# Attention steps of a fused kernel: three pieces of work around the first query logits change place

## The edit

In steps with a pair p - 2 (2 to 15), the last of the four context products comes behind the first query logits and their maxima instead of ahead of them, its copy to kctxT goes from ScalarE to VectorE, and fold_context comes behind the second key transposes, ahead of the second spread of reciprocals, instead of behind the first. The wait for that copy goes with it, from the first key transposes to the second. On VectorE the first normalisation of the queries ("first product") comes ahead of the subtraction of the zero points, and the scaling of the folded result comes behind the second such subtraction, ahead of the third normalisation. Step 1 and the last step keep context's copy on ScalarE.

```diff
--- before.py
+++ after.py
@@ -780,7 +780,6 @@
                     squared_norms()
                     q_maxima()
                     k_exps(3)
-                    context()
                 else:
                     context()
                     q_maxima()
@@ -1170,7 +1169,7 @@
                         pe.wait_ge(k_done, p + 1)
                     for slot in range(2 * OT):
                         b, ot = divmod(slot, OT)
-                        if combine and t == 0 and slot == 2 * OT - 1:
+                        if combine and t == (1 if residual else 0) and slot == 2 * OT - 1:
                             pe.wait_ge(pool_consts, 2)
                             pe.wait_ge(a_evac, r + 1)
                             if residual:
@@ -1309,16 +1308,16 @@
                 context(2)
                 squared_norms()
                 q_max_rows()
-                context(3)
                 q_logits(0)
                 spread_reciprocals(0)
                 less_max(0)
+                context(3)
                 k_transposed(0)
-                fold_context()
                 spread_reciprocals(1)
                 q_logits(1)
                 less_max(1)
                 k_transposed(1)
+                fold_context()
                 spread_reciprocals(2)
                 q_logits(2)
                 less_max(2)
@@ -1632,6 +1631,10 @@
                     dve.wait_ge(rden_step, 2 * r + 2)
                     dve.tensor_tensor(rden_parts[:, 1, :], rden[:, :], rden_parts[:, 0, :].bitcast(F32),
                                       ALU.subtract).then_inc(rden_ready, 1)
+
+                def context_copied():
+                    dve.wait_ge(a_mm, r + 1)
+                    dve.tensor_copy(kctxT[:, :], small[0]).then_inc(a_evac, 1)
 
                 def context_rows():
                     dve.wait_ge(ct_mm, p + 1)
@@ -1713,13 +1716,15 @@
                     return
                 if weights:
                     nibbles(p, *weights)
+                normalise(0)
+                context_copied()
+                if weights:
                     less_zero(p, *weights, 0)
-                normalise(0)
                 bound_norms(r2)
-                folded()
                 normalise(1)
                 if weights:
                     less_zero(p, *weights, 1)
+                folded()
                 normalise(2)
                 context_rows()
                 normalise(3)
```

## What the kernel has to compute

```python
qh = softmax(Wq @ layernorm(x), axis=-2) * SCALE     # over the 64 channels of a head
kh = softmax(Wk @ ctx, axis=-1)                      # over the 512 positions
vh = Wv @ ctx
context = einsum('bhdn,bhen->bhde', kh, vh)
out = einsum('bhde,bhdn->bhen', context, qh)
out = Wo @ out + bo
x = x + tanh(g_xattn) * (out / norm(out) * g * sqrt(64))
```

## The kernel as it stood

| | |
|---|---|
| median time | 666.49 us |
| profiled execution | 665.41 us, span 663.5 us |
| TensorE matmul busy | 643.1 us (97%), granted clock 0.996 |
| VectorE busy | 574.0 us (87%) |
| ScalarE busy | 486.6 us (73%) |
| GpSimd busy | 275.0 us (41%) |
| 50 to 220 us (steps 2 to 8, about) | PE 167.87, DVE 150.89, ACT 123.38 of 170.00 us |
| 220 to 390 us (the steps behind) | PE 167.64, DVE 141.19, ACT 123.06 of 170.00 us |

### One profiled run, no edit

One profiled execution on the slowest core, in us unless ns is written; L12 is line 12 of the kernel. 1 busy time (PEld: TensorE's weight loads), 2 busy tenths in 40 slices (PEclk: granted clock), 3 DMA queues, 4 the chain that ended last, 5 costly groups with the idle time before them and its releaser, 6 DMA issues.

```text
span 663.5 us, 14311 instructions
## 1 busy us (share of the span) xinstructions
PE 643.1 (97%) x5097; PEld 334.0 (50%) x5097; DVE 574.0 (87%) x789; ACT 486.6 (73%) x860; POOL 275.0 (41%) x366
## 2 busy tenths in 40 slices
PE   7899999999999999999999998999999999999996
PEld 6454554455455456455545543445444544454443
DVE  7778898899898888889888749899999899988996
ACT  4886677677678678667767756788877887777775
POOL 6312433324333342343336265455444444444442
PEclk8999999999999999999999999999999999999999
DMA  4113422321330421122120000000000000000002
GB/s 119 37 37 73 100 57 52 103 70 36 102 97 8 100 82 38 53 82 58 32 84 21 7 10 1 2 1 0 2 33 32 1 1 37 29 0 16 36 14 64
DMA packets 30619, 28.58 MB, mean 43 GB/s; under 512 B 18623, under 2 KB 20810, under 8 KB 30578
## 3 DMA queue, kind: packets, MB, share of 16 engines
q1 hardware_dynamic: 28170, 27.37, 15.3%
q10 hardware_dynamic: 2408, 0.70, 0.5%
HBM read 22.06 MB, written 4.23 MB: 40 GB/s over the span
## 4 chain that ended last, share of the span: by engine, by line
PE 84%; ACT 8%; DVE 4%; issue 1%; POOL 1%; SPq 0%; DMA 0%; DVEq 0%; POOLq 0%
PE small_pair L1070 8%; PE pair L1149 8%; PE pair L1359 8%; PE small_pair L1036 8%; PE pair L1360 7%; ACT eq L682 7%; PE pair L1022 6%; PE pair L1373 6%; PE pair L1382 6%; PE small_pair L1054 5%; PE small_pair L1359 4%; PE small_pair L1360 4%; PE pair L1001 3%; PE pair L1159 2%; PE pair L1134 2%
## 5 line engine op out<-in xcount | busy, mean ns | idle before, releaser
L1751 DVE SCALAR_TENSOR_TENSOR acc<-pair,scale_T,acc 128x512 f32<-128x512 f32 (+1 forms) x176 | 126.7, 747 | 12.2 <-ACT acc L818 6.4
L844 ACT ACTIVATE pair<-pair,rescale 128x512 f32<-128x512 f32 x119 | 74.9, 656 | 39.5 <-PE pair L1382 39.5
L1373 PE MATMUL pair<-in_hi,d_int 128*128 128x512 f32 (+1 forms) x176 | 100.8, 575 | 0.4 <-ACT in_hi L833 0.4
L1382 PE MATMUL pair<-in_lo,d_int 128*128 128x512 f32 (+1 forms) x176 | 100.3, 573 | 0.0
L673 ACT ACTIVATE ek<-pair,kneg 128x512 f32<-128x512 f32 x128 | 86.4, 682 | 17.9 <-DVE kneg L1618 17.9
L1359 PE MATMUL pair<-ek,w_gu 128*128 128x512 f16 (+1 forms) x235 | 91.1, 388 | 1.0 <-DVE acc L1751 0.6
L580 POOL TENSOR_TENSOR inter<-act_gate,acc 128x512 f32<-128x512 f32 (+1 forms) x43 | 55.0, 1278 | 86.8 <-ACT act_gate L826 86.8
L1360 PE MATMUL pair<-ekT,w_gu 128*128 128x512 f16 (+1 forms) x235 | 89.1, 379 | 0.0
L1623 DVE TENSOR_TENSOR eq<-eq,pair 128x1024 f32<-128x1024 f32 x64 | 77.8, 1215 | 9.8 <-PE pair L1134 9.3
L1613 DVE TENSOR_REDUCE qmax<-pair 128x16 f32<-128x1024 f32 x64 | 78.2, 1221 | 7.8 <-PE pair L1001 7.1
L682 ACT ACTIVATE eq<-pair 128x1024 f32<-128x1024 f32 x64 | 65.6, 1025 | 20.9 <-PE pair L1159 20.9
(11 more groups left out here) (199 smaller groups left out, 1275.9 us busy)
## 6 DMA issues: line engine op xcount, KB each, us to landing
xall<-in_x SPq DMA_DIRECT2D x16, 256.0 KB, 2.6
ctx_raw<-in_ctx SPq DMA_DIRECT2D x16, 256.0 KB, 2.8
out_x<-xall SPq DMA_DIRECT2D x16, 256.0 KB, 2.0
zero<-zeros_plus SPq DMA_DIRECT2D x8, 344.0 KB, 5.9
packed<-in_L_ffn_gate_qweight SPq DMA_DIRECT2D x4, 688.0 KB
packed<-in_L_ffn_up_qweight SPq DMA_DIRECT2D x4, 688.0 KB
packed<-in_L_ffn_down_qweight SPq DMA_DIRECT2D x10, 256.0 KB
zero<-zeros_plus SPq DMA_DIRECT2D x5, 256.0 KB, 4.8
```

What stands on the lines that cost most here:

```text
L1373: pe.matmul(z_bank[nt], d_int[0:w, it, nt * P:(nt + 1) * P], in_hi[0:w, n % 2, :], start=it == 0, stop=False, skip_group_check=True)
L1382: pe.matmul(z_bank[nt], d_int[0:w, it, nt * P:(nt + 1) * P], in_lo[0:w, n % 2, :], start=False, stop=True, skip_group_check=True).then_inc ...
L1751: dve.scalar_tensor_tensor(out=acc[0:w, n % 2, m, :], in0=gu_bank[(8 * n + job) % 3][0:w, :], scalar=scale_T[0:w, it, 4 * m + g:4 * m + g ...
```

## Expected

The prediction took a loop of ScalarE exponentials and TensorE logits as the bound, with VectorE's idle time limiting the gain: 8 x 0.26 + 6 x 0.48 = 5.0 us; 666.5 - 5.0 = 661.5 us, between 657.5 and 666.3.

## Timing with the edit

Change in run time: -0.37%.

The changed kernel takes 663.92 us (median of 9 runs, 663.38 to 664.53) against 666.49 us (median of 9 runs of the kernel before, 665.61 to 667.73). The ratio is 0.9963, 95% interval 0.9951 to 0.9975: faster by 2.6 us, half of the 5.0 us that were forecast. The profiled execution took 663.38 us, its span fell from 663.5 to 661.5 us.

The account below looks back on a forecast made before the run.

Parts of the forecast that it names:

- ScalarE's context copy taken away from ahead of the first exponential: Head of the query loop: without the 0.61 us copy on ScalarE, the first exponential starts about 0.55 us earlier.
- The folding overfills the first round: First round, TensorE: 0.69 us of folding overfills the time under the exponential; the second exponential could start some 0.7 us earlier.
- The second round has room for it: Second round, TensorE: the 0.69 us of folding products moved there from the first round find room.
- The sum, VectorE's idle time less its new copy of 0.69 us: VectorE, each step: idle 0.95 us (gate or up), 1.17 (down); after the copy 0.26 and 0.48 us stay as gain.
- The way to the other side: VectorE limits every step, late folding result delays context transposes and last reciprocals: 0.3 us more a step, 670.7 us; slower 0.11.

## Looking back

### Why the direction held and the size did not

The direction held; the size didn't: 5.0 us were forecast, 2.6 us came. A step has four query exponentials on ScalarE; a round is here the time from the start of one to the start of the next, and the folding is the 32 small products of fold_context. The main cause is TensorE's second round in each of 14 steps. With the folding of the context placed there, that round, from the second query exponential to the third, takes 2.68 us instead of 2.32, which gives back 0.36 of the 0.49 us won before it. With half of the folding left out the changed kernel takes 661.41 instead of 663.92 us.

The second round in step 8 of the kernel before starts with the exponential at 211.44 us (start us, duration us, engine, line, operation; PEld is the weight load of a matmul, the brackets hold how long the engine was idle and what ended it):

```profile
211.24 0.66 PE L1179 MATMUL pair<-ident,ek 64*128 64x64 f32 x16
...
211.95 0.19 PEld L1134 LDWEIGHTS pair<-rden_rows,spread 64*128 64x128 f32 x2 [0.19 <-DVE eq L1623]
...
212.52 0.19 PEld L1149 LDWEIGHTS pair<-xs_hi,wqT_hi 64*128 64x128 f32 x2 [0.38 <-ACT eq L682]
...
213.76 1.02 ACT L682 ACTIVATE eq<-pair 128x1024 f32<-128x1024 f32 x1 [0.37 <-PE pair L1159]
```

In step 8 of the changed kernel the second transposes start at 210.04, the second exponential at 210.09, the folding at 210.69, the spread of reciprocals at 211.31, the query logits at 211.66 and the third exponential at 212.77 us. From start to start, the pieces of this round in step 8, which the other 13 steps repeat within some hundredths:

| us | before | after | longer by |
|---|---|---|---|
| second transposes start ahead of the exponential by | 0.20 | 0.05 | 0.15 |
| transposes to what follows them | 0.71 | 0.65 | -0.06 |
| folding to spread of reciprocals | none | 0.62 | 0.62 |
| spread to query logits | 0.57 | 0.35 | -0.22 |
| query logits to the third exponential | 1.24 | 1.11 | -0.13 |
| the round | 2.32 | 2.68 | 0.36 |

So the places in which TensorE had waited took up 0.41 of the folding's 0.62 us, and 0.15 us came from transposes that start late.

- **ScalarE's context copy taken away from ahead of the first exponential, 0.55 us earlier.** Held: 0.56 us in the median, and the second exponential was 0.49 us early (0.7 forecast).
- **"The folding overfills the first round."** Failed. In the kernel before it was hidden: the second spread of reciprocals waited for VectorE's first normalisation in any case. Half of the folding left out of the kernel before gave 665.82 us against 666.27 us beside it, within the interval; moving only the folding made it slower, 668.06 us, and opened a wait of 0.58 us in its old place. By the timeline, what shortened the way to the second exponential was the context product: behind the maxima it lets the first logits and the first spread start earlier; in step 8 the spread stands 0.75 us behind ScalarE's copy of the query maxima instead of 1.71, and the first normalisation 1.29 instead of 2.14. VectorE's new order has a share in it: had the subtraction of the zero points (0.86 us) stayed ahead of the first normalisation, that could have started at 207.58 us instead of 206.99, and ended at 208.80 us, 0.16 us behind the start of the second spread (an estimate from step 8, where the work ahead of both ends at 205.80 + 0.92 = 206.72 us). No run moved either of the two alone.
- **"The second round has room for it."** Failed, and this is the step that cost most. In the kernel before, the timeline of step 8 has two waits in that round, 0.57 us in all: 0.38 us in which the weight load of the next logits waited for the exponential, and 0.19 us in which that of the spread waited for a normalisation. The folding and its loads take 0.62 us (210.69 to 211.31 in step 8 of the changed kernel). The second transposes also start late: first the context product (207.11 to 208.12 us) pushes back the first transposes, so ScalarE copies them late (until 209.90 us), and the second ones start only at 210.04 us, 0.05 us ahead of the second exponential instead of 0.20. The context product and the folding are one load on the same engine: with the product in the first round the folding can't stay there (put back, 675.84 us), and the second can take only part of it.
- **The sum, VectorE's idle time less its new copy of 0.69 us, as the gain of a step.** Failed, and it is the term by which the forecast's size was worked out. The right direction came from the earlier first exponential and the context product, not from this sum. With the copy cut to 8 of 512 columns (0.17 us) a step took 23.77 us against 23.76: the copy costs nothing, and with it off VectorE and back on ScalarE the kernel took 665.48 us, no less than 663.92. The forecast had made gate and down steps differ (0.26 and 0.48 us), because their idle times on VectorE differ; measured they gain alike, 0.13 to 0.14 us. Nor was all of that idle time free: the 0.24 us counted in step 8 is matched in the changed kernel by 0.27 us of waiting for the first spread of reciprocals, ahead of the first normalisation. The idle time of an engine that isn't on the path can't price a change.
- **The way to the other side, that the late scaling of the folded result holds up the last reciprocals.** It didn't happen in the changed kernel (the third round stayed at 2.31 us), but it is close: with half of the folding gone the last spread waited 0.24 us for VectorE, and the third round grew by 0.09 us.

The Trainium skill, page "Perfetto Trace Analysis", section "Identifying the Most-Contended Engine", says that TensorE's busy share in matmuls is a poor measure of how near a kernel is to what the engine can do, and names MFU (the matmul arithmetic done, as a share of the peak) and the busy share of the weight loads in its place. This case agrees on the matmuls: their busy time is 643.1 us before and 643.0 after, 97% both times, though the kernel is faster. The busy share of the weight loads doesn't show the change either, 334.0 and 330.9 us, 50% both times. What shows it is the idle time of the logits' weight loads behind the query exponential, which fell from 13.5 to 6.7 us; in the changed kernel:

```profile
its engine sat idle before it (us, times) until:
  ACT eq L682: 6.7, 20
```

What stays open: what the late start of the second transposes would cost without the folding. The table puts 0.15 us of the 0.36 us there, but no run changed it alone. With the context copy put back on ScalarE, ahead of the first copy of the transposes, the third exponential came 0.06 us later, which supports the link from that copy to the transposes but doesn't measure its full share. And of the 2.6 us between the medians the steps explain the 2.0 us by which the profiled executions' spans differ; the rest wasn't followed.

### What to carry to other kernels

Before work is moved "under" another engine's instruction, add up in that round all that the moved engine does between two releases, with the weight loads, and compare it with the idle time in front of the instruction that needs the release; here 0.62 us of folding met at most 0.57 us of waits, spread over two places, and 0.41 us of it was taken up. Ask also what the piece is hidden under where it stands: leaving half of it out there changed nothing that could be told (665.82 against 666.27 us), so that nothing could be won by its removal. Where a change moves several pieces, each may be right only with the others: the folding moved alone lost 1.8 us, and the rest of the change without it took 12 us more than the whole.

### What the runs showed of the hardware

A PSUM copy of 128 x 512 f32 takes 0.69 us on VectorE and 0.61 us on ScalarE; of 128 x 8, 0.17 us on VectorE. Two instructions of ScalarE overlap in the records: with the context copy back on ScalarE, the copy of the transposes at 210.59 us starts 0.13 us before the context copy ahead of it ends (210.11 + 0.61). So the piece in front held up the one behind it by 0.48 us from start to start, less than its own 0.61 us, on an engine that keeps its order.
